# Transposing nearly every tile's gates by DMA, with three output buffers throughout and the last two tiles interleaved in column bands

## The chip, the core and the metric

The kernel runs on one core of one Trainium2 chip. The metric is the device time of one execution in microseconds (us). One execution was also taken by the hardware profiler; its rows are what the text reads. In the rows PE is TensorE, PEld its weight loads, DVE VectorE, ACT ScalarE, POOL GpSimd, and SP the sync engine, which here only issues DMAs. A "q" behind an engine is its instruction queue.

## What is computed

A dynamic 1x1 convolution, then a linear layer with a mixture of LoRA experts, and a residual:

```
h   = gelu(gelu(cond @ W0 + b0) @ W1 + b1)            # cond: 128 samples x 128
att = softmax(h @ W2 + b2)                            # 128 x 8
agg_w, agg_b = einsum('bk,koi->boi', att, weight), att @ bias_k
y   = einsum('boi,bih->boh', agg_w, x) + agg_b[:, :, None]    # x: 128 x 32 x 512, float32
base    = y @ W_base.T + b_base
weights = sparsemax(y @ W_router.T + b_router)        # 8 experts
hE      = einsum('bsd,edr->bser', y, lora_A)          # rank 16
out = x + base + einsum('bser,bse,ero->bso', hE, weights, lora_B)
```

## The kernel before

The 4096 rows of x are 32 tiles of 128 rows (four samples of 32 channels each); a tile stays in SBUF in `xs` and its result is added in place. Per tile t:

- **mix(t)** (PE, L519): four 128-column blocks of x times `mixm`, a block-diagonal matrix with the four samples' aggregated weights, give y transposed in PSUM (`ps_y`, two buffers). ScalarE rounds it to `y_hi` (L252), VectorE makes the rest `y_lo` (L389).
- **project(t)** (PE, L534): 24 matmuls of 324 columns. The 648 columns are two halves, each 256 of the base layer, 64 of lora_A and 4 of the router; hi and lo parts make three products for each of four row blocks. The result is in one of three output buffers of two PSUM banks each.
- **route(t)** (VectorE, L407 to L425): eight small operations for the sparsemax and the gates; the result `g` is 128 x 128.
- g has to be transposed. Tiles 0 to 7, 30 and 31 do it on PE (`transpose_g`, L540), and `hi_gT` copies it out (L266). Tiles 8 to 29 (`BY_DMA`) do it by DMA: ScalarE splits g into its 16-bit halves (`part_g`, L272), issues a DMA transpose (L274), and one tile later joins the halves (`join_g`, L279) and rounds them (`gT_hi`, L281). VectorE makes `gT_lo` (L399).
- **lora_out(t)** (PE, L545): six matmuls of 256 columns add the LoRA part onto the base columns. For a tile transposed on PE it lies in the next tile's projection behind matmul 20 (`LORA_AT`), for a DMA tile two tiles later behind matmul 14 (`LATE_LORA_AT`).
- **finish(t)** (VectorE, L432) adds the result onto `xs`; SP stores the tile. GpSimd's **residual(t)** has before that added two rows of biases to `xs` (L215, L218), the first of them, `ab_row`, made by ScalarE (L261).

The order on each engine is written out by hand, and semaphores that count tiles tie the engines. The aggregated weights of all samples lie in PSUM banks 4 and 5 (`ps_agg`). The blocks of `mixm` for tiles 8 to 31 are copied from there during tiles 0 to 3 (`lay_out_mix`, L287 on ScalarE and L369 on VectorE), so the third output buffer, which is those banks, is in use only from tile 8 on. SP issues all 32 loads ahead of the first store. The last tile (`LAST`, 31) is not projected as the others: 12 matmuls of 136 columns first make its small columns (lora_A and router, L593), then 24 matmuls of 256 columns its base columns (`base`, L601), with the transposes and LoRA groups of tiles 29 to 31 placed between them by hand; the last LoRA group is waited for half by half, and so are the last two adds (L469) and stores (L196).

## Time and profile before

| | |
|---|---|
| time, median of 3 runs | 184.89 us (184.65 to 184.94) |
| the profiled execution: its own time | 184.67 us |
| its span in the profile | 182.9 us |
| TensorE clock granted, mean | 0.999 of full speed |
| PE busy | 177.3 us, 97% of the span |
| VectorE, GpSimd, ScalarE busy | 111.6, 95.4, 78.6 us |

The span goes from the first to the last instruction; the time of an execution is some 1.8 us longer. Busy times are sums over the whole span and tell nothing of who waits for whom: for that the chain (followed back from the last instruction, at each step to what released it) and the timelines are read.

### The profile page before, as it was taken

How to read it: one execution, taken by the hardware profiler on the slowest of the kernel's cores; microseconds unless marked ns; L12 is line 12 of the kernel's file. 1: busy time of each engine (PE TensorE's matmuls, PEld its weight loads, DVE VectorE, ACT ScalarE, POOL GpSimd, SP SyncE). 2: the span in 40 equal slices, each digit the busy share in tenths (PEclk: the TensorE clock that was granted, in tenths of full speed). 3: DMA queues.
4: the chain of work that ended last, by engine and by line, in shares of the span. 5: the costliest groups of instructions: out<-in, count | busy, mean ns of one | idle time of the engine just before them, and what ended most of it. 6: DMA issues, size and time to landing. Idle time of an engine off the chain costs nothing.

```text
span 182.9 us, 3439 instructions
## 1 busy us (share of the span) xinstructions
PE 177.3 (97%) x1266; PEld 172.7 (94%) x1266; DVE 111.6 (61%) x386; ACT 78.6 (43%) x169; POOL 95.4 (52%) x81
## 2 busy tenths in 40 slices
PE   7899999999999999999999999999999999999983
PEld 6487999999999999999999999999999999999973
DVE  2588877776555466566555565666555565665591
ACT  3765555332323354454334553454334543553420
POOL 8595944455544345555444445555444445555380
PEclk9999999999999999999999999999999999999999
DMA  5999999311101202122221122122221121222204
GB/s 179 351 337 397 387 386 388 125 57 57 53 8 57 72 14 77 57 74 72 75 72 58 28 75 69 60 75 72 72 73 41 50 72 58 75 72 72 74 27 147
DMA packets 16880, 20.87 MB, mean 114 GB/s; under 512 B 7512, under 2 KB 8024, under 8 KB 16864
## 3 DMA queue, kind: packets, MB, share of 16 engines
q1 hardware_dynamic: 10528, 19.21, 29.0%
q10 hardware_dynamic: 6336, 1.44, 3.9%
q8 instruction: 10, 0.16, 0.4%
q14 instruction: 6, 0.05, 0.1%
HBM read 10.82 MB, written 8.39 MB: 105 GB/s over the span
## 4 chain that ended last, share of the span: by engine, by line
PE 94%; DVE 3%; ACT 1%; issue 0%; POOL 0%; DVEq 0%; POOLq 0%
PE ps_o L534 59%; PE ps_y L519 15%; PE ps_o L545 12%; PE ps_o L481 1%; PE ps_o L475 1%; PE ps_o L507 1%; PE ps_o L601 1%; ACT L299 1%; DVE gT_lo L399 1%; PE ps_o L560 1%; PE ps_o L515 1%; PE ps_o L540 0%; PE ps_y L489 0%; DVE g L425 0%; PE ps_y L492 0%
## 5 line engine op out<-in xcount | busy, mean ns | idle before, releaser
L215 POOL TENSOR_TENSOR xs<-xs,ab_row 128x512 f32<-128x512 f32 x32 | 40.9, 1278 | 73.7 <-ACT ab_row L261 73.7
L534 PE MATMUL ps_o<-proj_hi,y_hi 128*128 128x324 f32 x240 | 58.7, 326 | 0.0
L534 PE MATMUL ps_o<-proj_lo,y_hi 128*128 128x324 f32 x240 | 55.4, 312 | 0.0
L534 PE MATMUL ps_o<-proj_hi,y_lo 128*128 128x324 f32 x240 | 55.0, 310 | 0.0
L218 POOL TENSOR_TENSOR xs<-xs,b_base 128x512 f32<-128x512 f32 x32 | 41.6, 1300 | 4.6
L432 DVE TENSOR_TENSOR xs<-ps_o,xs 128x512 f32<-128x512 f32 x31 | 21.4, 692 | 32.1 <-PE ps_o L545 32.1
L534 PEld LDWEIGHTS ps_o<-proj_hi,y_lo 128*128 128x128 f32 x240 | 40.5, 188 | 0.0
L252 ACT CAST y_hi<-ps_y 128x512 fp32r<-128x512 f32 x31 | 18.2, 586 | 50.7 <-PE ps_y L519 50.6
L534 PEld LDWEIGHTS ps_o<-proj_lo,y_hi 128*128 128x128 f32 x240 | 39.6, 188 | 0.0
L534 PEld LDWEIGHTS ps_o<-proj_hi,y_hi 128*128 128x128 f32 x240 | 39.0, 189 | 0.1
L261 ACT ACTIVATE ab_row<-csum,abias 128x512 f32<-128x512 f32 x32 | 23.2, 726 | 28.2 <-issue 28.1
L519 PE MATMUL ps_y<-mixm,xs 128*128 128x128 f32 x248 | 32.7, 275 | 0.2 <-issue 0.2
L519 PEld LDWEIGHTS ps_y<-mixm,xs 128*128 128x128 f32 x248 | 31.2, 191 | 0.8 <-issue 0.6
L389 DVE TENSOR_TENSOR y_lo<-ps_y,y_hi 128x512 fp32r<-128x512 f32 x31 | 21.4, 690 | 0.4 <-ACT y_hi L252 0.4
L545 PE MATMUL ps_o<-lb_hi,gT_hi 128*128 128x256 f32 x64 | 18.1, 283 | 0.2 <-DVE gT_lo L399 0.2
L545 PE MATMUL ps_o<-lb_lo,gT_hi 128*128 128x256 f32 x64 | 18.0, 281 | 0.0
L545 PE MATMUL ps_o<-lb_hi,gT_lo 128*128 128x256 f32 x64 | 17.9, 279 | 0.0
L407 DVE TENSOR_TENSOR ps_o<-ps_o,zb 128x8 f32<-128x8 f32 x31 | 5.3, 172 | 18.1 <-PE ps_o L534 17.8
L545 PEld LDWEIGHTS ps_o<-lb_hi,gT_hi 128*128 128x128 f32 x64 | 12.1, 189 | 0.5 <-DVE gT_lo L399 0.4
L545 PEld LDWEIGHTS ps_o<-lb_hi,gT_lo 128*128 128x128 f32 x64 | 12.2, 190 | 0.0
L545 PEld LDWEIGHTS ps_o<-lb_lo,gT_hi 128*128 128x128 f32 x64 | 12.0, 188 | 0.0
L279 ACT COPY gT<-gT_parts 128x256 uint16<-128x256 uint16 x22 | 10.8, 490 | 0.1
(100 smaller groups left out, 165.3 us busy)
## 6 DMA issues: line engine op xcount, KB each, us to landing
xs<-x_in_dram SPq DMA_DIRECT2D x32, 256.0 KB, 8.9
out_dram<-xs SPq DMA_DIRECT2D x31, 256.0 KB, 2.0
proj_raw<-proj_dram SPq DMA_DIRECT2D x4, 388.0 KB, 4.2
gT_parts<-g_parts ACTq DMA_TRANSPOSE x22, 2.3
lb_raw<-lora_b_dram SPq DMA_DIRECT2D x1, 256.0 KB, 6.2
b_base<-b_row_dram SPq DMA_DIRECT2D x1, 256.0 KB, 7.2
out_dram<-xs SPq DMA_DIRECT2D x2, 128.0 KB, 1.8
cond_sb<-cond_dram SPq DMA_DIRECT2D x1, 205.0 KB, 2.6
```

Of the source, the lines that this page charges most:

```text
L215: nc.gpsimd.tensor_tensor(xs[:, t, :], xs[:, t, :], ab_row[:, t % 2, :], ALU.add).then_inc(x_ab_done, 1)
L218: nc.gpsimd.tensor_tensor(xs[:, t, :], xs[:, t, :], b_base[:, :], ALU.add).then_inc(x_sum_done, 1)
L252: nc.scalar.copy(y_hi[:, t % 2, :, :], ps_y(t % 2)).then_inc(y_hi_done, 1)
L261: nc.scalar.activation(ab_row[:, t % 2, :].rearrange("p (h n) -> p h n", h=2), csum[:, :, 0:BH], ACT.Copy, scale=abias[:, t, :]).then_inc( ...
L279: nc.scalar.copy(gT[:, p, :].bitcast(U16).rearrange("p (n h) -> p h n", h=2), gT_parts[:, p, :, :]).then_inc(joined, 1)
L299: nc.scalar.activation(warm[:, :], warm[:, :], ACT.Exp).then_inc(warmed, 1)
L389: nc.vector.tensor_tensor(y_lo[:, t % 2, :, :], ps_y(t % 2), y_hi[:, t % 2, :, :].bitcast(F32), ALU.subtract).then_inc(y_lo_done, 1)
L407: nc.vector.tensor_tensor(z.rearrange("p (h e) -> p h e", h=2), ps[:, :, HH:HH + EH], zb[:, t, :].rearrange("p (h e) -> p h e", h=2), ALU. ...
L432: nc.vector.tensor_tensor(xs[:, t, :].rearrange("p (h n) -> p h n", h=2), ps_out(t)[:, :, 0:BH], xs[:, t, :].rearrange("p (h n) -> p h n", ...
L519: return nc.tensor.matmul(ps[:, c, :], xs[:, t, c * P:(c + 1) * P], mixm[:, t, :], start=True, stop=True)
L534: mm = nc.tensor.matmul(ps_out(t)[:, h, 0:HALF], a[:, t % 2, c, :], b[:, c, h, :], start=(m < 2), stop=(m >= 6 * C - 2), skip_group_check= ...
L545: mm = nc.tensor.matmul(ps_out(t)[:, h, 0:BH], a[:, t % 2, :], b[:, h * BH:(h + 1) * BH], start=False, stop=(n == 2), skip_group_check=True)
```

## The change

- `BY_DMA` is tiles 0 to 27 instead of 8 to 29; tiles 28 to 31 are transposed on PE. LoRA groups of tiles 0 to 7 move to behind matmul 14 of two tiles later.
- The part of `ps_agg` for tiles 8 to 31 is copied flat to SBUF (`agg_late`), lower 64 partitions by ScalarE and upper 64 by VectorE, while tile 0 is handled; the copies into `mixm` read `agg_late` (`late_mix`). The output buffer of tile t is t mod 3 from the start; PE waits at tile 2 for both flat copies.
- Loads: tiles 0 to 5 ahead, then the load of tile t+6 ahead of the store of tile t.
- The projection's columns are put in another order, so that the small columns lie in the middle of the 648; PSUM and `csum` views follow (`ps_half`, `ps_base`, `ps_small`).
- The end: tile 31 is projected in two bands of 324 columns, the middle one (all small columns and 188 base columns) amid tile 30's projection and the outer one after it, 12 matmuls each. Tile 31's LoRA group is in the same bands. Tile 30 comes last, in two halves. The last stores are issued by SP and ScalarE; the outer band of tile 31 is two stores.

```diff
     EARLY = 8
+    AHEAD = 6
     LAST = TILES - 1
     TRANSPOSE_AT, LORA_AT, LATE_LORA_AT = 12, 20, 14
+
+
+    BY_DMA = range(TILES - 4)
+    SMALL = HALF - BH
+    QUARTER = HALF // 2
+    SIDE = QUARTER - SMALL
     BUFS = 3
-    BY_DMA = range(EARLY, TILES - 2)
...
-    def out_buffer(t):
-
-        return t % 2 if t < EARLY else (2, 0, 1)[(t - EARLY) % BUFS]
-
-    def last_in_buffer(t):
-        return max((u for u in range(t) if out_buffer(u) == out_buffer(t)), default=None)
...
-        xs = sb("xs", [P, TILES, D])
+        xs = sb("xs", [P, TILES + 1, D])
         mixm = sb("mixm", [P, TILES, P])
+        agg_late = sb("agg_late", [P, NG, B - SPT * EARLY])
...
+        def ps_half(t, h):
+            return ps_out(t)[:, h, SMALL * (1 - h):SMALL * (1 - h) + HALF]
+
+        def ps_base(t):
+            return ps_out(t)[:, :, SMALL:HALF]
+
+        def ps_small(t):
+            b = 2 * (t % BUFS) * 512 + HALF
+            return ps_o_flat[:, b:b + 2 * (512 - HALF)].rearrange("p (h n) -> p h n", h=2)[:, :, 0:SMALL]
+
         def ps_gT(t):
-            return ps_out(t)[:, 0, HALF:HALF + P]
+            return ps_out(t)[:, 1, HALF:HALF + P]
...
+        ps_mid_last, ps_outer_last = ps_out(LAST)[:, 0, 0:HALF], ps_out(LAST)[:, 1, 0:HALF]
+        ps_small_last = ps_mid_last[:, SIDE:SIDE + 2 * SMALL].rearrange("p (h n) -> p h n", h=2)
+        ps_mid_base = ps_out(LAST)[:, 0, 0:2 * (HALF - SIDE)].rearrange("p (h n) -> p h n", h=2)[:, :, 0:SIDE]
+        ps_outer_base = ps_outer_last.rearrange("p (h n) -> p h n", h=2)
...
+        def mid(row):
+
+            return row[:, QUARTER:QUARTER + 2 * SIDE].rearrange("p (h n) -> p h n", h=2)
+
+        def outer(row):
+
+            return row[:, 0:2 * (D - QUARTER)].rearrange("p (h n) -> p h n", h=2)[:, :, 0:QUARTER]
...
+        def late_mix(copy, j, s):
+
+            q = slice(CH * s, CH * s + CH)
+            return copy(mixm[q, EARLY:TILES, q].rearrange("p t (g j) -> p j t g", j=OG)[:, j],
+                        agg_late[CH * j:CH * j + CH].rearrange("p g (t s) -> p s t g", s=SPT)[:, s])
...
-            for t in range(3, TILES):
+            for t in range(3, AHEAD):
                 load(t)
-            for t in range(LAST):
+            for t in range(LAST - 1):
+                if t + AHEAD < TILES:
+                    load(t + AHEAD)
                 store(t)
-            for h in range(2):
-                sp.wait_ge(half_done, h + 1)
-                half = slice(h * BH, (h + 1) * BH)
-                sp.dma_start(out_t[LAST][:, half], xs[:, LAST, half]).then_inc(stored, 16)
-            sp.wait_ge(stored, 16 * (TILES + 1))
+            xs_last = xs[:, LAST:TILES + 1, :].rearrange("p t d -> p (t d)")
+            sp.wait_ge(mid_done, 1)
+            sp.dma_start(mid(out_t[LAST]), mid(xs_last)).then_inc(stored, 16)
+            sp.wait_ge(half_done, 1)
+            sp.dma_start(out_t[LAST - 1][:, 0:BH], xs[:, LAST - 1, 0:BH]).then_inc(stored, 16)
+            sp.wait_ge(stored, 16 * (TILES + 3))
...
+            late = slice(0, P // 2)
+            nc.scalar.copy(agg_late[late], ps_agg[late, :, SPT * EARLY:]).then_inc(agg_act, 1)
             act.wait_ge(mixm_zeroed, 2)
-            for t in range(TILES):
-                if t > 0 and t + 2 < TILES:
+            act.wait_ge(agg_act, 1)
+            for t in range(LAST - 1):
+                if t > 0:
                     hi_y(t + 2)
                 if t - 1 in BY_DMA:
                     join_g(t - 1)
                 if t in BY_DMA:
                     part_g(t)
-                elif t < LAST:
-                    hi_gT(t, ps_gT(t))
-                if t + 1 < TILES:
-                    scale_csum(t + 1)
+                scale_csum(t + 1)
+                if t not in BY_DMA:
+                    hi_gT(t, ps_gT(t), t + 1)
                 if t < 4:
-                    cp = lay_out_mix(slice(EARLY, TILES), quadrants[2 * t:2 * t + 2])
+                    for j, s in quadrants[2 * t:2 * t + 2]:
+                        cp = late_mix(nc.scalar.copy, j, s)
                     if t == 3:
                         cp.then_inc(mixm_act, 1)
-            hi_gT(LAST, ps_gT_last)
+            scale_csum(LAST)
+            hi_gT(LAST, ps_gT_last, LAST)
+            hi_gT(LAST - 1, ps_gT(LAST - 1), TILES)
+
+            row = out_t[LAST].rearrange("p (h n) -> p h n", h=2)
+            xs_last = xs[:, LAST:TILES + 1, :].rearrange("p t d -> p (t d)")
+            act.wait_ge(outer_done, 1)
+            act.dma_start(row[:, 0, 0:QUARTER], outer(xs_last)[:, 0]).then_inc(stored, 16)
+            act.dma_start(row[:, 1, BH - QUARTER:BH], outer(xs_last)[:, 1]).then_inc(stored, 16)
+            act.wait_ge(half_done, 2)
+            act.dma_start(out_t[LAST - 1][:, BH:D], xs[:, LAST - 1, BH:D]).then_inc(stored, 16)
...
             for t in range(LAST - 1):
-                route(t, ps_out(t)[:, :, BH:HALF], route_scratch(ps_out(t)[:, 1, :], HALF))
+                route(t, ps_small(t), route_scratch(ps_out(t)[:, 0, :], HALF + SMALL), t + 1)
                 if t == 0:
                     dve.wait_ge(lb_hi_done, 1)
-                    nc.vector.tensor_tensor(lb_lo[:, :], lb_raw[:, :], lb_hi[:, :].bitcast(F32),
+                    nc.vector.tensor_tensor(lb_lo[:, 0:D], lb_raw[:, :], lb_hi[:, 0:D].bitcast(F32),
                                             ALU.subtract).then_inc(lb_lo_done, 1)
-                elif t + 2 < TILES:
+                else:
                     lo_y(t + 2)
+                if t - 1 in BY_DMA:
+                    lo_gT(t - 1, gT[:, (t - 1) % 2, :], t)
                 if t not in BY_DMA:
-                    lo_gT(t, ps_gT(t))
-                if t - 1 in BY_DMA:
-                    lo_gT(t - 1, gT[:, (t - 1) % 2, :])
+                    lo_gT(t, ps_gT(t), t + 1)
                 if t == 0:
                     lo_y(2)
+                    late = slice(P // 2, P)
+                    nc.vector.tensor_copy(agg_late[late], ps_agg[late, :, SPT * EARLY:]).then_inc(agg_dve, 1)
                     dve.wait_ge(mixm_zeroed, 2)
-                if t < 4:
-                    cp = lay_out_mix(slice(EARLY, TILES), quadrants[2 * t:2 * t + 2])
-                    if t == 3:
+                    dve.wait_ge(agg_dve, 1)
+                elif t <= 4:
+                    for j, s in quadrants[2 * t - 2:2 * t]:
+                        cp = late_mix(nc.vector.tensor_copy, j, s)
+                    if t == 4:
                         cp.then_inc(mixm_dve, 1)
+                if t == LAST - 2:
+                    route(LAST, ps_small_last, route_scratch(ps_scratch_last, HALF), LAST)
+                if t - 1 in BY_DMA:
+                    finish(t - 1)
                 if t not in BY_DMA:
                     finish(t)
-                if t - 1 in BY_DMA:
-                    finish(t - 1)
-            route(LAST - 1, ps_out(LAST - 1)[:, :, BH:HALF], route_scratch(ps_out(LAST - 1)[:, 1, :], HALF))
-            lo_gT(LAST - 2, gT[:, (LAST - 2) % 2, :])
-            route(LAST, ps_small_last, route_scratch(ps_y_all[:, LAST % 2, :], 384),
-                  in_gap=lambda: lo_gT(LAST - 1, ps_gT(LAST - 1)))
-            finish(LAST - 2)
-            lo_gT(LAST, ps_gT_last)
-            finish(LAST - 1)
+            lo_gT(LAST, ps_gT_last, LAST)
+            route(LAST - 1, ps_small(LAST - 1), route_scratch(ps_out(LAST - 1)[:, 0, :], HALF + SMALL), TILES)
+            xs_last = xs[:, LAST:TILES + 1, :].rearrange("p t d -> p (t d)")
             dve.wait_ge(x_sum_done, TILES)
+            dve.wait_ge(mid_mm, 1)
+            nc.vector.tensor_tensor(mid(xs_last), ps_mid_base, mid(xs_last), ALU.add).then_inc(mid_done, 1)
+            lo_gT(LAST - 1, ps_gT(LAST - 1), TILES)
+            dve.wait_ge(outer_mm, 1)
+            nc.vector.tensor_tensor(outer(xs_last), ps_outer_base, outer(xs_last), ALU.add).then_inc(outer_done, 1)
             for h in range(2):
                 dve.wait_ge(half_mm, h + 1)
-                xh = xs[:, LAST, h * BH:(h + 1) * BH]
-                nc.vector.tensor_tensor(xh, ps_base_last[:, h, 0:BH], xh, ALU.add).then_inc(half_done, 1)
+                xh = xs[:, LAST - 1, h * BH:(h + 1) * BH]
+                nc.vector.tensor_tensor(xh, ps_base(LAST - 1)[:, h], xh, ALU.add).then_inc(half_done, 1)
...
-            for t in range(1, LAST):
+            for t in range(1, LAST - 1):
                 pe.wait_ge(y_lo_done, t)
                 if t == 1:
                     pe.wait_ge(csum_small_done, 1)
                     pe.wait_ge(csum_base_done, 1)
-                if last_in_buffer(t) is not None:
-                    pe.wait_ge(out_done, last_in_buffer(t) + 1)
+                if t == 2:
+                    pe.wait_ge(agg_act, 1)
+                    pe.wait_ge(agg_dve, 1)
+                if t >= BUFS:
+                    pe.wait_ge(out_done, t - BUFS + 1)
+                project(t, 0, TRANSPOSE_AT)
                 if t - 1 not in BY_DMA:
-                    project(t, 0, TRANSPOSE_AT)
-                    transpose_g(t - 1, ps_gT(t - 1))
-                    project(t, TRANSPOSE_AT, LORA_AT)
-                    if t == 1:
-                        pe.wait_ge(lb_lo_done, 1)
+                    transpose_g(t - 1, ps_gT(t - 1), t)
+                project(t, TRANSPOSE_AT, LATE_LORA_AT)
+                if t == 2:
+                    pe.wait_ge(lb_lo_done, 1)
+                if t - 2 in BY_DMA:
+                    lora_out(t - 2)
+                project(t, LATE_LORA_AT, LORA_AT)
+                if t - 1 not in BY_DMA:
                     lora_out(t - 1)
-                    project(t, LORA_AT, 6 * C).then_inc(proj_mm, 1)
-                else:
-                    project(t, 0, LATE_LORA_AT)
-                    if t - 2 in BY_DMA:
-                        lora_out(t - 2)
-                    project(t, LATE_LORA_AT, 6 * C).then_inc(proj_mm, 1)
+                project(t, LORA_AT, 6 * C).then_inc(proj_mm, 1)
                 if t + 2 == EARLY:
                     pe.wait_ge(mixm_act, 2)
                     pe.wait_ge(mixm_dve, 2)
-                if t + 2 < TILES:
-                    mix(t + 2)
-
+                mix(t + 2)
+
+            pe.wait_ge(y_lo_done, LAST - 1)
+            pe.wait_ge(out_done, LAST - BUFS)
+            project(LAST - 1, 0, 3 * C)
+            transpose_g(LAST - 2, ps_gT(LAST - 2), LAST - 1)
+
+            def project_last(cols, ps, first, last):
+                for m in range(first, last):
+                    c, (a, b) = m // 3, ((y_hi, proj_hi), (y_hi, proj_lo), (y_lo, proj_hi))[m % 3]
+                    quarters = b[:, c, :, :].rearrange("p h n -> p (h n)").rearrange("p (q n) -> p q n", q=4)
+                    mm = nc.tensor.matmul(ps, a[:, LAST % 2, c, :], quarters[:, cols, :], start=(m == 0),
+                                          stop=(m == 3 * C - 1), skip_group_check=True)
+                return mm
+
+            def lora_last(ps, cols):
+                for n, (a, b) in enumerate(((gT_hi, lb_hi), (gT_hi, lb_lo), (gT_lo, lb_hi))):
+                    mm = nc.tensor.matmul(ps, a[:, LAST % 2, :], cols(b), start=False, stop=(n == 2), skip_group_check=True)
+                return mm
+
+            MID, OUTER = slice(1, 3), slice(0, 4, 3)
             pe.wait_ge(y_lo_done, LAST)
-            for m in range(3 * C):
-                c, (a, b) = m // 3, ((y_hi, proj_hi), (y_hi, proj_lo), (y_lo, proj_hi))[m % 3]
-                mm = nc.tensor.matmul(ps_small_last, a[:, LAST % 2, c, :], b[:, c, :, BH:HALF],
-                                      start=(m == 0), stop=(m == 3 * C - 1))
-            mm.then_inc(proj_mm, 1)
-
-            def base(first, last):
-                for m in range(first, last):
-                    c, n, h = m // 6, m % 6 // 2, m % 2
-                    a, b = ((y_hi, proj_hi), (y_hi, proj_lo), (y_lo, proj_hi))[n]
-                    nc.tensor.matmul(ps_base_last[:, h, 0:BH], a[:, LAST % 2, c, :], b[:, c, h, 0:BH],
-                                     start=(m < 2), stop=(m >= 6 * C - 2), skip_group_check=True)
-
-            pe.wait_ge(out_done, last_in_buffer(LAST) + 1)
-            base(0, 2)
-            transpose_g(LAST - 1, ps_gT(LAST - 1))
-            base(2, 6)
+            pe.wait_ge(out_done, LAST - BUFS + 1)
+            project_last(MID, ps_mid_last, 0, 3 * C).then_inc(proj_mm, 1)
             lora_out(LAST - 2)
-            base(6, 9)
-            transpose_g(LAST, ps_gT_last, start=True)
-            lora_out(LAST - 1)
-            base(9, 6 * C)
+            project(LAST - 1, 3 * C, LORA_AT)
+            transpose_g(LAST, ps_gT_last, LAST, start=True)
+            project(LAST - 1, LORA_AT, 6 * C).then_inc(proj_mm, 1)
+            project_last(OUTER, ps_outer_last, 0, 2)
+            pe.wait_ge(gT_lo_done, LAST)
+            lora_last(ps_mid_base, mid).then_inc(mid_mm, 1)
+            project_last(OUTER, ps_outer_last, 2, 10)
+            transpose_g(LAST - 1, ps_gT(LAST - 1), TILES)
+            project_last(OUTER, ps_outer_last, 10, 3 * C)
+            lora_last(ps_outer_base, outer).then_inc(outer_mm, 1)
             pe.wait_ge(gT_lo_done, TILES)
             for h in range(2):
-                lora_half(LAST, h).then_inc(half_mm, 1)
+                lora_half(LAST - 1, h).then_inc(half_mm, 1)
...
-    proj = np.concatenate([wbT, la, wrT], axis=2).reshape(D, -1)
+    halves = [np.concatenate([wbT[:, 0], la[:, 0], wrT[:, 0]], axis=1), np.concatenate([la[:, 1], wrT[:, 1], wbT[:, 1]], axis=1)]
+    proj = np.concatenate(halves, axis=1)
```

## Rows read from the trace of the kernel before

**Rows 1.** The page: span, PE and DMA rates (GB/s in 40 equal slices).

```profile
span 182.9 us, 3439 instructions
...
PE 177.3 (97%) x1266; PEld 172.7 (94%) x1266; DVE 111.6 (61%) x386; ACT 78.6 (43%) x169; POOL 95.4 (52%) x81
...
GB/s 179 351 337 397 387 386 388 125 57 57 53 8 57 72 14 77 57 74 72 75 72 58 28 75 69 60 75 72 72 73 41 50 72 58 75 72 72 74 27 147
```

**Rows 2.** The chain that ended last, in order of time: start us, us, what.

```profile
17.75 1.78 PE ps_o L534 x12
...
22.14 0.89 PE ps_y L519 x8
...
59.15 0.89 PE ps_y L519 x8
...
66.57 0.79 PE ps_o L545 x6
...
170.13 0.70 PE ps_o L545 x6
```

**Rows 3.** Timelines in a steady tile: start us, us, engine line.

```profile
163.40 0.49 ACT L279 COPY gT<-gT_parts 128x256 uint16<-128x256 uint16 x1
163.92 0.30 ACT L281 CAST gT_hi<-gT 128x128 fp32r<-128x128 f32 x1
...
164.56 1.18 ACTq L274 DMA_TRANSPOSE gT_parts<-g_parts  x1
165.79 0.73 ACT L261 ACTIVATE ab_row<-csum,abias 128x512 f32<-128x512 f32 x1 [1.26 <-issue]
...
164.25 0.29 DVE L399 TENSOR_TENSOR gT_lo<-gT,gT_hi 128x128 fp32r<-128x128 f32 x1
...
162.90 1.30 POOL L218 TENSOR_TENSOR xs<-xs,b_base 128x512 f32<-128x512 f32 x1
```

**Rows 4.** DMA issues of the page: engine, count, us from issue to landing.

```profile
gT_parts<-g_parts ACTq DMA_TRANSPOSE x22, 2.3
```

**Rows 5.** Timelines of ACT and DVE where tile 0 is routed.

```profile
18.27 0.62 ACT L319 CAST lb_hi<-lb_raw 128x512 fp32r<-128x512 f32 x1
...
20.52 0.98 ACT L287 COPY mixm<-ps_o 32x192 f32<-32x192 f32 x2
...
18.77 0.29 DVE L425 TENSOR_TENSOR g<-hb,ps_o 128x128 f32<-128x128 f32 x1
```

**Rows 6.** Groups by form, ACT and DVE: count | busy us, mean ns.

```profile
L313 ACT COPY csum<-ps_o 128x512 f32<-128x512 f32 x1 | 0.6, 592 | 0.0
...
L382 DVE COPY v<-ps_o 128x324 f32<-128x324 f32 x1 | 0.5, 496 | 0.0
```

**Rows 7.** Timelines of DVE and GpSimd at the old change-over.

```profile
65.88 0.47 DVE L399 TENSOR_TENSOR gT_lo<-gT,gT_hi 128x128 fp32r<-128x128 f32 x1
...
64.90 1.30 POOL L218 TENSOR_TENSOR xs<-xs,b_base 128x512 f32<-128x512 f32 x1
```

**Rows 8.** Timeline of PE, the twelve last 136-column matmuls.

```profile
172.24 0.27 PE L593 MATMUL ps_y<-proj_lo,y_hi 128*128 128x136 f32 x1
...
173.35 0.28 PE L593 MATMUL ps_y<-proj_hi,y_lo 128*128 128x136 f32 x1
```

**Rows 9.** The chain again, the end.

```profile
172.37 0.17 DVE ps_o L407
...
173.96 1.02 DVE gT_lo L399
...
177.63 1.76 PE ps_o L601 x15
```

**Rows 10.** Timelines of PE, DVE and SP at the very end.

```profile
179.81 0.28 PE L545 MATMUL ps_o<-lb_hi,gT_lo 128*128 128x256 f32 x1
...
179.85 0.76 DVE L469 TENSOR_TENSOR xs<-ps_o,xs 128x256 f32<-128x256 f32 x2 [1.42 <-PE ps_o L545]
...
180.30 0.81 SPq L196 DMA_DIRECT2D out_dram<-xs  x2
```

More of the change, by code:

```diff
@@ L65, in adaln_ffn_program @@
         lb_raw = sb("lb_raw", [P, D])
-        lb_hi = sb("lb_hi", [P, D], F32R)
-        lb_lo = sb("lb_lo", [P, D], F32R)
-        csum = sb("csum", [P, 2, HALF])
+        lb_hi = sb("lb_hi", [P, 2 * D], F32R)
+        lb_lo = sb("lb_lo", [P, 2 * D], F32R)
+        csum_all = sb("csum", [P, 2 * (HALF + SMALL)])
         ones = sb("ones", [P, P])
@@ L145, in adaln_ffn_program @@
         agg_mm, mixm_zeroed, mixm_act, mixm_dve = (sem(n) for n in ("agg_mm", "mixm_zeroed", "mixm_act", "mixm_dve"))
+        agg_act, agg_dve = sem("agg_act"), sem("agg_dve")
         proj_hi_done = [sem(f"proj_hi_done{c}") for c in range(C)]
@@ L260, in scale_csum, with hi_gT @@
                     act.wait_ge(x_ab_done, t - 1)
[L261 removed]
+                nc.scalar.activation(ab_row[:, t % 2, :].rearrange("p (h n) -> p h n", h=2), csum_base,
                                      ACT.Copy, scale=abias[:, t, :]).then_inc(ab_row_done, 1)
[L264 to L265 removed]
+            def hi_gT(t, ps, count):
+                act.wait_ge(gT_mm, count - len(BY_DMA))
                 nc.scalar.copy(gT_hi[:, t % 2, :], ps).then_inc(gT_hi_done, 1)
             def part_g(t):
[L270 removed]
+                p, n = t % 2, t - BY_DMA[0] + 1
                 act.wait_ge(g_done, t + 1)
@@ L312, in _ @@
             act.wait_ge(csum_small_done, 1)
-            nc.scalar.copy(csum[:, :, 0:BH], ps_csum[:, :, 0:BH]).then_inc(csum_base_done, 1)
+            nc.scalar.copy(csum_base, ps_csum_base).then_inc(csum_base_done, 1)
             act.wait_ge(abias_done, SPT)
@@ L318, in _ @@
             act.wait_ge(lb_in, 16)
-            nc.scalar.copy(lb_hi[:, :], lb_raw[:, :]).then_inc(lb_hi_done, 1)
+            nc.scalar.copy(lb_hi[:, 0:D], lb_raw[:, :]).then_inc(lb_hi_done, 1)
+            late = slice(0, P // 2)
+            nc.scalar.copy(agg_late[late], ps_agg[late, :, SPT * EARLY:]).then_inc(agg_act, 1)
             act.wait_ge(mixm_zeroed, 2)
-            for t in range(TILES):
-                if t > 0 and t + 2 < TILES:
+            act.wait_ge(agg_act, 1)
+            for t in range(LAST - 1):
+                if t > 0:
                     hi_y(t + 2)
@@ L533, in project, with transpose_g @@
                         pe.wait_ge(proj_lo_done[c], 1)
-                    mm = nc.tensor.matmul(ps_out(t)[:, h, 0:HALF], a[:, t % 2, c, :], b[:, c, h, :],
+                    mm = nc.tensor.matmul(ps_half(t, h), a[:, t % 2, c, :], b[:, c, h, :],
                                           start=(m < 2), stop=(m >= 6 * C - 2), skip_group_check=True)
                 return mm
-            def transpose_g(t, ps, start=False):
-                pe.wait_ge(g_done, t + 1)
+            def transpose_g(t, ps, count, start=False):
+                pe.wait_ge(g_done, count)
                 nc.tensor.matmul(ps, g[:, t % 2, :], ident, is_transpose=True, start=start, stop=True,
@@ L544, in lora_half @@
                 for n, (a, b) in enumerate(((gT_hi, lb_hi), (gT_hi, lb_lo), (gT_lo, lb_hi))):
-                    mm = nc.tensor.matmul(ps_out(t)[:, h, 0:BH], a[:, t % 2, :], b[:, h * BH:(h + 1) * BH],
+                    mm = nc.tensor.matmul(ps_base(t)[:, h], a[:, t % 2, :], b[:, h * BH:(h + 1) * BH],
                                           start=False, stop=(n == 2), skip_group_check=True)
@@ L559, in _ @@
             for h in range(2):
-                mm = nc.tensor.matmul(ps_out(0)[:, h, 0:HALF], mixm[:, 0, :], v0[:, h, :], start=True, stop=True,
+                mm = nc.tensor.matmul(ps_half(0, h), mixm[:, 0, :], v0[:, h, :], start=True, stop=True,
                                       skip_group_check=True)
```

45 lines of the change are left out of this document (22 added, 23 removed).

## The prediction

> **What bounds the kernel now.** I read the page first, then the chain of waits, then the timelines of the two places that the change rebuilds. The page says that TensorE (PE) is busy for 97% of the span of 182.9 us [rows 1]. The chain makes that exact: from 17.75 us until tile 30's projection is done it never leaves PE. One tile is 24 projection matmuls of 324 columns (12 of them take 1.78 us, so 0.149 us each), six LoRA matmuls (0.70 us) and eight mix instructions (0.89 us) [rows 2]. Starts of the mix are 5.29 us apart while tiles 0 to 7 are transposed on PE (22.14 to 59.15 us is seven tiles). Later the LoRA groups start 5.18 us apart (66.57 to 170.13 us is twenty), 5.17 without the 0.09 us by which the first is longer; the difference of 0.11 us is the one transpose instruction [rows 2]. So only three things can shorten the run: fewer PE instructions, fewer columns-plus-overhead on PE, or less PE idling; in this trace that idling is in the tail. ScalarE, VectorE, GpSimd and the DMAs matter only where they hold PE up.
>
> **Part 1, six PE transposes fewer.** Before, 10 tiles are transposed on PE (0 to 7, 30, 31); after, 4 (28 to 31). Early: 8 x 0.11 = 0.88 us off the path. At the old change-over one LoRA group takes 0.79 instead of 0.70 us [rows 2]: its `gT_lo` took 0.47 us [rows 7] instead of 0.29 [rows 3]. That goes too: 0.09 us. Tiles 28 and 29 get their transposes back: 0.22 us, booked in part 4.
>
> **Part 2, what the early DMA transposes ask of ScalarE.** A steady DMA tile, with S the start of its projection (162.88 us), shows ScalarE's round: `y_hi` first, join of the previous tile from S+0.52 to S+1.34, split (`g_parts`) in the 0.4 us up to S+1.68, the issue of the transpose (1.18 us, during which ScalarE runs nothing), `ab_row` from S+2.91 to S+3.64 [rows 3]. The transpose lands 2.3 us after its issue begins [rows 4]: S+3.98, 1.7 us before the next join would start. In tiles 0 to 3 two late copies (0.98 us per pair [rows 5]) come behind `ab_row`: S+4.7, inside the 5.17 us. They now read SBUF instead of PSUM; no row has that source. Bounds: a pair between 0.8 us (two of the splits, which read SBUF) and 1.2 us (two of the 512-element copies of rows 6); I take 1.05, nearest the same shape. Only above 1.5 us would it delay the next `y_hi`. So from the second early tile on ScalarE keeps up.
>
> The first one does not. Walk it:
> - `g` of tile 0 is ready at 19.06 us, `lb_hi` ends at 18.89 [rows 5]. The new flat copy of 64 partitions x 768 elements comes in between. ScalarE took 0.59 us for 512 elements of PSUM [rows 6], so at most 0.89 us; I take 0.8, as part of it is fixed: until about 19.65. VectorE took 0.50 us for 324 [rows 6], so at most 1.18; I take 1.0, behind `lb_lo` and `y_lo` of tile 2: until about 21.3.
> - Split 19.65 to 20.05, issue to 21.25 (landing at 22.4), `ab_row` 1 until 22.0, first pair of late copies until 23.05.
> - PE, without transpose and LoRA in tile 1, ends 24 matmuls at 17.75 + 3.58 = 21.33 and the mix at 22.22. Both flat copies are done by then, so PE's new waits (`agg_act`, `agg_dve`) cost nothing; the margin is 0.9 us on VectorE's side. The first LoRA group is due after 14 matmuls, at 24.30.
> - ScalarE reads that mix only at 23.05 (0.8 us late), joins from 23.55, and has `gT_hi` at 24.37.
> - `gT_lo` of a DMA tile has both inputs in SBUF. GpSimd's residual of tile 1 starts when `ab_row` 1 is there, 22.15, and its two adds end at 24.85 (1.28 and 1.30 us, 0.14 between them). The trace shows what such a meeting costs: the operation at 65.88 us took 0.47 us and ended just after GpSimd's add (64.90 to 66.20) [rows 7], and one in the tail took 1.02 us of the chain [rows 9], against 0.29 in the steady tile [rows 3]. So `gT_lo` 0 runs from 24.85 to 25.15.
> - The LoRA group starts at about 25.2: **PE stalls 0.9 us once.** With no meeting on the port it would be 0.45; with copies at the cheap ends, 0; with dear ends 1.3. I take 0.9, from the nearest rows.
>
> The Trainium skill (SBUF — State Buffer, Who interferes with whom) says that a VectorE instruction with two SBUF inputs and a GpSimd instruction that reads SBUF exclude each other for a whole instruction. By that rule, with which the two long rows agree, the stall is 0.9 us. The same section says that a VectorE copy from SBUF to SBUF can take both ports and shut GpSimd out. That speaks against the change, since eight late copies per engine pass to such a form. Here they would lie at S+1.7 to S+2.7, while GpSimd is idle from S+1.32 [rows 3] until `ab_row` comes, so the sum is the same by it.
>
> After the stall everything shifts together and tile 2 has its slack again: ScalarE's `y_hi` is on time (27.7 against 28.4 us), `gT_lo` is needed at S+2.08 and is there at S+1.67 [rows 3].
>
> **Part 3, edits priced at nothing.** Three output buffers throughout: PE waits for `out_done` of three tiles back. A DMA tile's LoRA ends at S+2.8 of the projection two tiles on (170.13 + 0.70 against 168.05, one period behind 162.88), its add some 0.8 us later, S+3.6 [rows 2, 10], and the buffer is wanted at S+5.17: 1.6 us of cover, without which PE would idle by the lack in each tile. The rearranged projection columns and PSUM offsets keep each matmul at 324 columns. Paced loads: load t+6 goes out behind store t-1, at about S+4, and its data moves around the next S; 256 KB move at some 390 GB/s in 0.7 us (the peak of the page's GB/s line is 397 [rows 1]), the transposed data before S+3.98. They don't meet; and tile t+6 is mixed some 17 us after its issue, more than twenty times as long as its data move. SP's order puts the store of t behind one more issue (some 0.4 us, half of the 0.81 in rows 10), which nobody waits for. The start up to 17.75 us stays: PE waits there for VectorE's copies, which the diff leaves.
>
> **Part 4, the end.** Before, the last tile is 12 matmuls of 136 columns 0.111 us apart (1.34 us in all) [rows 8] and 24 of 256 columns (15 take 1.76 us, 0.117 each, 2.82) [rows 9]: 4.16 us. After, 24 of 324 columns: 3.58, 0.58 less. Its LoRA becomes 3 of 188 columns (between the 0.111 and 0.117 of its neighbours) and 3 of 324 (0.149): 0.79 instead of 0.70, 0.09 more. Two more transposes: 0.22 more. Net work: 0.27 us less.
>
> Idle time: before, from S=162.88 PE's work is two projections 7.16, a mix 0.89, last tile 4.16, five LoRA groups 3.5, two transposes 0.22: 15.93 us, while the last add pair ends at 180.61, S+17.73 [rows 10]; less the 0.52 us of adds behind PE's end (180.09), PE took 17.21, 1.28 more than its work. The chain leaves PE there: for route 30, for `gT_lo` 29 (the 1.02 us one) and for route 31 behind it [rows 9]. After, with S the start of projection 29:
> - projection 29 with transpose 28 and LoRA 27 and 28 ends at 5.07, the mix at 5.96; 12 matmuls of tile 30 and transpose 29 end at 7.86. `y_lo` 31 follows route 29 (5.2 to 7.1, it was held by finish 28) and is ready at 7.8: no wait or 0.1.
> - middle band to 9.65, LoRA 29 to 10.35, 8 matmuls to 11.54. Route 31 starts at 9.8 and takes 1.6 (172.37 to 173.96 [rows 9]): `g` 31 at 11.4, just in time. Transpose 31, 4 matmuls: 12.25; 2 outer: 12.55. `gT_lo` 31 at 12.45: no wait.
> - LoRA middle to 12.9, 8 outer to 14.08. Route 30 runs 12.4 to 14.0: transpose 30 waits at most 0.1 to 0.2. Outer ends 14.5, its LoRA 14.95, `gT_lo` 30 at 15.0, so LoRA 30 runs 15.05 to 15.75 (records to 15.9).
> - VectorE: outer add 15.15 to 15.65, two half adds to 16.38. GpSimd's last residual ends at 12.9: out of the way.
>
> So the last add ends at S+16.4 instead of S+17.73: 1.35 us earlier. Behind it, before: 2.29 us to the end of the span, with the second store issued 0.1 us late behind the first (0.81 us for two [rows 10]). After, the last store is ScalarE's third; two outer stores issued at 15.65 block it until 16.5: 0.15 us late, and four transfers instead of two finish together. I take 2.36 us behind the last add. The end gains 1.28 us; bounds: 0.5, if both just-in-time routes cost 0.3 each and the small stores 0.2, and 1.6, if none waits.
>
> **Sum.** Against the profiled execution, 184.67 us (span 182.9 and 1.77 around it): -0.88 -0.09 +0.9 -1.28 = -1.35, 183.3. That execution lies 0.22 us under the median of the runs shown, 184.89, so the forecast is 184.89 - 1.35 = 183.5 us.
>
> **Rivals.**
> - *No first stall* (0.2). If ScalarE's copy and late pair are at their cheap ends, the join comes 0.5 us earlier, but it still meets GpSimd's add; both have to fall away. Then 182.6 us.
> - *The end gives half* (0.17). Transposes 31 and 30 both hang on a route finished in the same 0.1 us. Each 0.3 us of lateness there, and stores that queue, leave 0.5 to 0.7 us of gain: 184.2 us. For it: the old tail lost 1.28 us in just such places.
> - *ScalarE overloaded in tiles 0 to 3* (0.1). If a late pair costs over 1.5 us, each of the next three tiles is late by the excess; at 1.8 us each, three times 0.3: 184.4 us. Against it: 0.98 us now.
> - *Slower: transposes land late behind paced loads* (0.05). Deciding point: a landing has 1.7 us before the join and `gT_lo` another 0.4 before PE. A transfer of 256 KB holds the engines 0.7 us, so even store and load together (1.4 us) are hidden. Were each landing 2.3 us late, 28 tiles would lose 0.2 us each: 184.89 - 1.35 + 5.6 = 189.1 us. At 2.16 us late it is already 0.3 us slower than before.
> - *No change* (0.03): the early gain eaten as forecast, the end as before: 184.8.
>
> **Numbers.** The forecast has 0.45, with 183.1 to 183.9 as its own range; the others as given. About 0.2% (0.37 us) is what a measurement of this kernel can tell from no change. Faster: forecast, no first stall, half the end and most of the ScalarE rival, 0.88; same 0.07; slower 0.05. The range 182.3 to 184.5 takes in the first three rivals, down to a free first tile with the end's best bound, and leaves 0.1 to 0.15 outside.
>
> **What would show it.** Seven mixes 5.17 us apart before 60 us, with one longer step at the first LoRA group and VectorE's `gT_lo` as releaser (over 0.5 us long); PE starting projection 29 within 0.3 us of 162.8; no wait on the loads; in the tail 24 matmuls 0.149 us apart and the last add near 179.2 us. I am wrong if the first stall is absent or repeats in each early tile, or if transposes 31 and 30 wait over 0.3 us.

## The result and the profile after

The changed kernel takes 184.24 us (median of 9 runs, 184.10 to 184.78) against 184.89 us before (9 runs, 184.65 to 185.78): ratio 0.9966, 95% interval 0.9953 to 0.998. It is faster by about 0.65 us. That is inside the wide range given (182.3 to 184.5), outside the forecast's own (183.1 to 183.9), and less than half of the 1.4 us that was forecast.

The page of the profile after (its own execution: 184.21 us), the lines that answer to [rows 1]:

```profile
span 182.3 us, 3428 instructions
...
PE 175.9 (96%) x1248; PEld 171.4 (94%) x1248; DVE 111.9 (61%) x388; ACT 84.9 (47%) x182; POOL 95.5 (52%) x81
...
GB/s 172 362 328 74 18 14 131 116 129 135 99 102 93 112 129 120 129 131 117 94 99 97 129 124 124 129 129 100 102 80 126 133 117 129 76 72 58 58 61 115
```

PE is busy 1.4 us less and the span is only 0.6 us shorter: PE idles more. The GB/s line shows the pacing: the burst ends after 14 us instead of 32. Where the idling is, the chain says, which now leaves PE after 17.8 us (start us, us, what):

```profile
17.82 0.59 ACT y_hi L292
18.41 0.52 ACT lb_hi L359
18.93 0.70 ACT agg_late L361
...
20.13 1.27 ACTq L314
...
21.45 0.72 ACT ab_row L301
22.17 0.44 ACT mixm L196
...
22.62 0.56 ACT mixm L196
...
23.19 0.59 ACT y_hi L292
...
24.20 0.31 ACT gT_hi L321
...
24.53 0.67 DVE gT_lo L452
...
25.33 0.95 PE ps_o L603 x6
...
28.66 2.08 PE ps_o L592 x14
...
163.27 1.80 PE ps_o L592 x12
```

This is the walk of the prediction's part 2, link by link: flat copy, split and issue of the transpose, `ab_row`, two late copies, `y_hi` of tile 3 (0.9 us late), join, and a `gT_lo` of 0.66 us. GpSimd beside it:

```profile
22.31 1.29 POOL L255 TENSOR_TENSOR xs<-xs,ab_row 128x512 f32<-128x512 f32 x1 [1.44 <-PE ps_y L577]
23.75 1.28 POOL L258 TENSOR_TENSOR xs<-xs,b_base 128x512 f32<-128x512 f32 x1
```

GpSimd's second add ends at 25.03, `gT_lo` at 25.19 and the LoRA group starts at 25.33. From 28.66 on the period is 5.177 us (163.27 - 28.66 over 26 tiles), against 5.17 in [rows 2]. In the tail the last add and the stores, timelines of DVE, ScalarE and SP, answering to [rows 10]:

```profile
178.93 0.77 DVE L527 TENSOR_TENSOR xs<-ps_o,xs 128x256 f32<-128x256 f32 x2
...
178.91 0.35 ACTq L386 DMA_DIRECT2D out_dram<-xs  x1
179.29 0.45 ACTq L387 DMA_DIRECT2D out_dram<-xs  x1
179.78 0.46 ACTq L389 DMA_DIRECT2D out_dram<-xs  x1
...
179.38 0.33 SPq L236 DMA_DIRECT2D out_dram<-xs  x1
```

The last add ends at 179.70, 16.43 us behind the start of projection 29; before it was 17.73. Then 2.60 us pass to the end of the span, before 2.29.

So the spans differ in four places: the start of projection 1 (17.75 before, 17.80 after) +0.05, which is within the scatter of single executions (e12 below starts it at 18.08); from there to projection 29 (145.13 before, 145.47 after) +0.34; to the last add -1.30; behind it +0.31. Together -0.60. The early transposes, meant to be shorter work for PE, gave nothing; the end gave all.

### The profile page after: what moved, and what is told of

The parts are those of the page before. It is cut to its first block, busy times and chain, and to the rows that moved or that the text cites. A ratio compares the mean times of both kernels' runs of the same rounds, so it can differ in the third digit from the quotient of the medians.

```text
span 182.3 us, 3428 instructions
## 1 busy us (share of the span) xinstructions
PE 175.9 (96%) x1248; PEld 171.4 (94%) x1248; DVE 111.9 (61%) x388; ACT 84.9 (47%) x182; POOL 95.5 (52%) x81
## 4 chain that ended last, share of the span: by engine, by line
PE 92%; ACT 4%; DVE 1%; ACTq 1%; issue 0%; POOL 0%; POOLq 0%
PE ps_o L592 56%; PE ps_y L577 15%; PE ps_o L603 12%; PE ps_o L658 2%; PE ps_o L539 1%; PE ps_o L533 1%; PE ps_o L565 1%; ACT L339 1%; ACTq L314 1%; ACT y_hi L292 1%; PE ps_o L618 1%; PE ps_o L573 1%; ACT mixm L196 1%; PE ps_o L664 0%; PE ps_y L547 0%
## 5 line engine op out<-in xcount | busy, mean ns | idle before, releaser
L592 PE MATMUL ps_o<-proj_hi,y_hi 128*128 128x324 f32 x240 | 58.0, 323 | 0.0
L483 DVE TENSOR_TENSOR xs<-ps_o,xs 128x512 f32<-128x512 f32 x30 | 20.7, 691 | 31.5 <-PE ps_o L603 31.5
L603 PE MATMUL ps_o<-lb_hi,gT_hi 128*128 128x256 f32 x62 | 17.6, 284 | 1.0 <-DVE gT_lo L452 1.0
L603 PE MATMUL ps_o<-lb_lo,gT_hi 128*128 128x256 f32 x62 | 17.4, 281 | 0.0
L319 ACT COPY gT<-gT_parts 128x256 uint16<-128x256 uint16 x28 | 13.8, 493 | 0.0
L603 PEld LDWEIGHTS ps_o<-lb_hi,gT_lo 128*128 128x128 f32 x62 | 11.6, 188 | 0.0
```

Of the source, the lines that this page charges most:

```text
L319: nc.scalar.copy(gT[:, p, :].bitcast(U16).rearrange("p (n h) -> p h n", h=2), gT_parts[:, p, :, :]).then_inc(joined, 1)
L483: nc.vector.tensor_tensor(xs[:, t, :].rearrange("p (h n) -> p h n", h=2), ps_base(t), xs[:, t, :].rearrange("p (h n) -> p h n", h=2), ALU. ...
L592: mm = nc.tensor.matmul(ps_half(t, h), a[:, t % 2, c, :], b[:, c, h, :], start=(m < 2), stop=(m >= 6 * C - 2), skip_group_check=True)
L603: mm = nc.tensor.matmul(ps_base(t)[:, h], a[:, t % 2, :], b[:, h * BH:(h + 1) * BH], start=False, stop=(n == 2), skip_group_check=True)
```

## The experiments

Medians in us; "before" is the kernel before, run on the same chip in the same batch. e1 to e4, e5 to e8 and e9 to e12 are three batches on three chips, and the changed kernel was measured apart from them, so runs of different batches are better compared by their ratios than by their medians.

| run | median | before | ratio (95%) |
|---|---|---|---|
| e1 late copies one tile later | 183.16 | 184.98 | 0.9904 (0.9884 to 0.9923) |
| e2 GpSimd waits | 184.48 | 184.98 | 0.9970 (0.9956 to 0.9984) |
| e3 both | 183.66 | 184.98 | 0.9931 (0.9913 to 0.9949) |
| e4 tile 0 on PE | 184.12 | 184.98 | 0.9949 (0.9931 to 0.9966) |
| e5 e1 + short memset | 183.07 | 184.84 | 0.9900 (0.9887 to 0.9914) |
| e6 e1 unpaced | 189.97 | 184.84 | 1.0274 (1.0259 to 1.0289) |
| e7 e1 without outer stores | 183.01 | 184.84 | 0.9897 (0.9881 to 0.9913) |
| e8 e1 + split outer stores | 182.90 | 184.84 | 0.9897 (0.9880 to 0.9913) |
| e9 e1 + long memset | 183.63 | 184.96 | 0.9929 (0.9913 to 0.9946) |
| e10 new end only | 183.99 | 184.96 | 0.9959 (0.9945 to 0.9974) |
| e11 e8, 12 loads ahead | 183.11 | 184.96 | 0.9897 (0.9877 to 0.9917) |

**e1, late copies of ScalarE in tiles 1 to 4.**

```diff
-                if t < 4:
-                    for j, s in quadrants[2 * t:2 * t + 2]:
+                if 1 <= t <= 4:
+                    for j, s in quadrants[2 * t - 2:2 * t]:
```

> The changed kernel with ScalarE's late copies moved from tiles 0 to 3 to tiles 1 to 4, as VectorE's are. In the changed kernel the first LoRA group starts at 25.33 us and is due at 24.27. Theory A (the port: gT_lo of tile 0 has both inputs in SBUF and has to wait for GpSimd's second residual add of tile 1, which ends at 25.03): y_hi comes 0.9 us earlier, but route of tile 1 and y_lo of tile 3 keep VectorE until 23.9 and then gT_lo waits for 25.03 all the same: LoRA at 25.3 to 25.4, time the same within 0.1 us. Theory B (ScalarE's queue alone makes the stall): gT_lo ends at 24.2 and the LoRA group starts at 24.3 to 24.4, 0.9 to 1.0 us faster than the changed kernel, 1.6 us faster than before.

Theory B came in: 1.8 us faster than before. Yet the meeting on the port didn't vanish, it changed sides. Timelines of ScalarE, DVE and GpSimd in e1:

```profile
23.31 0.30 ACT L321 CAST gT_hi<-gT 128x128 fp32r<-128x128 f32 x1
...
23.76 0.28 DVE L452 TENSOR_TENSOR gT_lo<-gT,gT_hi 128x128 fp32r<-128x128 f32 x1
24.07 1.66 DVE L196 COPY mixm<-agg_late 32x192 f32<-32x192 f32 x2
...
22.34 1.30 POOL L255 TENSOR_TENSOR xs<-xs,ab_row 128x512 f32<-128x512 f32 x1 [1.44 <-PE ps_y L577]
23.79 1.39 POOL L258 TENSOR_TENSOR xs<-xs,b_base 128x512 f32<-128x512 f32 x1
```

The LoRA group starts at 24.35 us in e1's chain. `gT_lo` starts in the gap between GpSimd's two adds (23.64 to 23.79), and now GpSimd's second add is the longer one (1.39 us). The pair of VectorE's late copies takes 1.66 us there, and 0.67 in the changed kernel: it ends 0.55 us behind GpSimd's add (25.18), so here the copies seem to have waited for the port (in e5 and e9 they take 1.66 us too and end 0.56 us behind the add). The add of tile 0's result behind them is late by that: its LoRA group is through at 25.14 and it runs from 25.74 to 26.43. That cost PE nothing, since route 2 could not start before 26.64 and projection 3, which needs tile 0's buffer, starts at 27.53.

**e2, GpSimd's residual 1 behind `gT_lo` 0; e3, both edits.**

```diff
                 pool.wait_ge(ab_row_done, t + 1)
+                if t == 1:
+                    pool.wait_ge(gT_lo_done, 1)
```

> The changed kernel with one wait more: GpSimd starts the residual of tile 1 only when gT_lo of tile 0 is done. ScalarE's order as in the changed kernel, so gT_hi is there at 24.50. Theory A (the port has 0.37 us of the stall): gT_lo takes 0.29 instead of 0.66 us, LoRA starts at 24.95; then the residual of tile 2 ends near 30.2 and gT_lo of tile 1 meets it, 0.1 to 0.3 us of a new stall: net 0.1 to 0.35 us faster than the changed kernel. Theory B (queue alone): gT_lo is as long as before and the time is the same.

> Both edits together: late copies one tile later and GpSimd's residual of tile 1 behind gT_lo of tile 0. Theory A (queue and port each hold the first LoRA group, and either alone is enough for it): gT_lo of tile 0 runs 23.9 to 24.2, LoRA starts at 24.3 to 24.4 without a stall. GpSimd is then late by one tile: its residual of tile 2 ends near 29.6, gT_lo of tile 1 waits for it and ends at 29.9 against 29.6 due: 0.3 to 0.4 us of stall there. Net 0.8 to 0.9 us faster than the changed kernel. Theory B (queue alone): as in the run with the shift alone.

In e2 `gT_lo` 0 takes 0.29 us as forecast, but GpSimd, a tile late, then holds the next one. Timelines of DVE and GpSimd in e2:

```profile
29.88 0.91 DVE L454 TENSOR_TENSOR gT_lo<-gT,gT_hi 128x128 fp32r<-128x128 f32 x1
...
29.35 1.29 POOL L260 TENSOR_TENSOR xs<-xs,b_base 128x512 f32<-128x512 f32 x1
```

The net is nothing: 184.48 against 184.24 us, ratios 0.9970 and 0.9966. e3 has no stall at tile 0 and one at tile 1 (the same 0.91 us `gT_lo`): 0.5 us behind e1, 0.6 ahead of the changed kernel, where 0.8 to 0.9 was expected. Theory A was right on the steps of both runs and too hopeful on both nets.

**e4, tile 0 transposed on PE** (`BY_DMA = range(1, TILES - 4)`, with `hi_gT` of tile 0 ahead of `ab_row` and PE's wait for `lb_lo` in tile 1; e10 has the last two edits as well).

> The changed kernel with tile 0 transposed on PE as before (tiles 1 to 27 by DMA), so the late transpose of tile 0 is gone and with it both causes. One PE transpose more (0.11 us). If the 1.24 us by which tile 3 starts late in the changed kernel all hang on tile 0's DMA transpose: projection of tile 3 starts at 27.5 to 27.6 instead of 28.66, and the kernel is 1.1 us faster than the changed one. If instead ScalarE's load in tiles 0 to 3 (late copies beside splits and joins) is the cause, the stall moves to tile 1's LoRA group and the time stays within 0.3 us of the changed kernel.

The second reading, in part: the stall moved to tile 1, whose LoRA group starts at 30.09 us and takes 0.99, behind a `gT_lo` of 0.53 us that meets GpSimd again. The time is 0.12 us under the changed kernel's by medians and 0.3 us by the ratios, whose intervals overlap. So tile 0's transpose as such does not make the stall. That ScalarE's late copies alone make it is not shown here, for a second cause came in. Timelines of ScalarE and DVE in e4:

```profile
24.54 0.41 ACT L312 COPY g_parts<-g 128x256 uint16<-128x256 uint16 x1 [0.54 <-DVE g L478]
...
22.32 0.69 DVE L485 TENSOR_TENSOR xs<-ps_o,xs 128x512 f32<-128x512 f32 x1
...
24.22 0.29 DVE L478 TENSOR_TENSOR g<-hb,ps_o 128x128 f32<-128x128 f32 x1
```

VectorE adds tile 0's result ahead of route 1 here, behind its flat copy, so `g` of tile 1 is there only at 24.51 (changed kernel: 23.21), and ScalarE waits for it. The late copies then come behind it and make `y_hi` late once more.

**e5 and e9, a VectorE memset ahead of `gT_lo` 0, 128x128 and 128x512.**

```diff
+                if t == 1:
+                    nc.vector.memset(filler[:, :], 0.0)
                 if t - 1 in BY_DMA:
                     lo_gT(t - 1, gT[:, (t - 1) % 2, :], t)
```

> The kernel with the late copies one tile later (183.16 us; its gT_lo of tile 0 runs from 23.76 us, in the gap between GpSimd's two adds of residual 1, 22.34 to 23.64 and 23.79 on), plus one VectorE memset of 128x128 on an unused tile just ahead of gT_lo of tile 0, 0.15 us of work. Theory A (the port goes to whoever asks first, for a whole instruction): gT_lo now asks at 23.9, behind the start of the second add, and is held until that ends, 25.1; it ends at 25.4, the LoRA group starts at 25.5 to 25.6 and the kernel is 1.1 to 1.3 us slower than without the memset. Theory B (no port conflict in this place, only ScalarE's queue mattered): gT_lo ends 0.15 us later, at 24.2, inside what LoRA can take: within 0.2 us.

> As the run with the short memset, with 128x512 elements, some 0.55 us of work, ahead of gT_lo of tile 0. The short one (0.17 us) left gT_lo starting 0.12 us behind the recorded start of GpSimd's second add, which it still overtook. Theory A (the port is taken for a whole instruction, a little behind GpSimd's recorded start): gT_lo now asks 0.5 us behind that start and is held until the add ends: over 0.6 us long, LoRA about 1.1 us late, the kernel 1.0 to 1.2 us slower than without a memset (183.16 us). Theory B (only VectorE's own lateness counts): gT_lo takes 0.29 us, LoRA starts 0.4 to 0.5 us late, the kernel is that much slower.

Theory A fell in this form, both times. Timelines of ScalarE, DVE and GpSimd in e5, then in e9:

```profile
23.45 0.30 ACT L322 CAST gT_hi<-gT 128x128 fp32r<-128x128 f32 x1
...
23.96 0.17 DVE L496 MEMSET filler<- 128x128 f32 x1
24.04 0.23 DVE L453 TENSOR_TENSOR gT_lo<-gT,gT_hi 128x128 fp32r<-128x128 f32 x1
...
23.92 1.48 POOL L259 TENSOR_TENSOR xs<-xs,b_base 128x512 f32<-128x512 f32 x1
```

```profile
23.66 0.30 ACT L322 CAST gT_hi<-gT 128x128 fp32r<-128x128 f32 x1
...
24.24 0.48 DVE L496 MEMSET filler<- 128x512 f32 x1
24.64 0.23 DVE L453 TENSOR_TENSOR gT_lo<-gT,gT_hi 128x128 fp32r<-128x128 f32 x1
...
24.12 1.88 POOL L259 TENSOR_TENSOR xs<-xs,b_base 128x512 f32<-128x512 f32 x1
```

`gT_lo` starts 0.12 and 0.52 us behind the recorded start of GpSimd's add and isn't held. GpSimd's add is: 1.39, 1.48 and 1.88 us in e1, e5 and e9, ending 1.13 to 1.14 us behind `gT_lo` each time. So recorded starts don't tell who has the port. In the runs of the changed kernel's family another instant goes with the outcome: `gT_hi`, on which `gT_lo` waits, ended ahead of the start of GpSimd's second add where `gT_lo` won (e5: 23.75 against 23.92; e1: 23.61 against 23.79; e9: 23.96 against 24.12) and behind it where it lost (changed kernel: 24.50 against 23.75). But it does not decide alone, as the tail of the kernel before shows (timelines of ScalarE, DVE and GpSimd; the 1.02 us of [rows 9]):

```profile
172.58 0.30 ACT L281 CAST gT_hi<-gT 128x128 fp32r<-128x128 f32 x1
...
173.67 0.29 DVE L425 TENSOR_TENSOR g<-hb,ps_o 128x128 f32<-128x128 f32 x1
173.88 1.10 DVE L399 TENSOR_TENSOR gT_lo<-gT,gT_hi 128x128 fp32r<-128x128 f32 x1
...
173.55 1.28 POOL L218 TENSOR_TENSOR xs<-xs,b_base 128x512 f32<-128x512 f32 x1
```

`gT_hi` had ended at 172.88, 0.67 us ahead of the add, and `gT_lo` lost all the same. The instruction ahead of it, `g`, had not started when the add did; in e1 the one ahead of it, `y_lo`, was running. That `gT_lo` claims the port once its wait is met and the instruction ahead of it runs fits e1, the changed kernel and this row. In e5 and e9 the memset ahead of it starts 0.04 and 0.12 us behind the add's recorded start, so there either `gT_lo` claimed the port from further back or the memset held it first. No run takes that apart, and the rule stays open. The long memset cost 0.5 us, VectorE's own lateness.

**e6, all loads ahead of the first store; e11, 12 ahead** (`AHEAD = TILES`, and `AHEAD = 12` on e8).

> The kernel with the late copies one tile later, with all 32 loads issued ahead of the first store, as before the change. Theory A (pacing is needed: in the kernel before the loads keep the engines full until about 32 us, and the transposes of tiles 0 to 2 would have to land among them): landing of the first transposes takes 3 to 4 us instead of 2.3, tile 0's join starts 0.5 to 1.3 us late, PE stalls by as much and more if gT_lo then meets a GpSimd add; 0.5 to 1.5 us slower. Theory B (the loads are priced at nothing either way; ScalarE's queue gets its share): landing stays at 2.3 to 2.7 us and the time is the same within 0.2 us.

> The kernel with late copies one tile later and the outer stores split (182.90 us), with 12 loads instead of 6 ahead of the first paced one. Their data are in by about 16 us, before the first transpose is issued near 20 us. Theory A (unpaced loads hurt because their data and the transposes share the DMA engines at the same time): landing 2.3 to 2.5 us, the same time within 0.2 us. Theory B (any deep backlog of loads, or a load issued between, holds transposes up): landing over 3 us for the first ones, 0.5 us or more slower.

Pacing is what the early transposes live on. e6 is 6.8 us slower than e1 and slower than before. Its chain:

```profile
20.65 7.12 DMA gT_parts<-g_parts
...
28.93 6.10 DMA gT_parts<-g_parts
...
36.24 0.99 PE ps_o L603 x6
```

Two landings of 7.1 and 6.1 us instead of 2.3; the third was issued at 36.2 us, with the loads through, and the next join found it landed. The loss was more than four times the upper end of theory A. A second effect lies inside it: PE, idle for 4.23 us at the first landing, came back at a granted clock of 0.50 (1.2 GHz) from 29 to 32 us, with 324-column matmuls 0.27 us apart instead of 0.149. By their spacing that is about 1.4 us of PE's time (an estimate from these rows), but it lies inside the wait for the second landing, on which PE still idled 0.36 us. In e11 the 12 loads are in before the first transpose goes out: landings 2.3 to 2.4 us, the time within 0.2 us of e8. So it is loads still in flight or queued when the transposes go out that hurt, not the number issued ahead; these two runs don't part in flight from queued.

**e7 and e8, the stores at the end.** e7 leaves out both outer stores; e8 has SP issue one of them:

```diff
+            sp.wait_ge(outer_done, 1)
+            sp.dma_start(row[:, 0, 0:QUARTER], outer(xs_last)[:, 0]).then_inc(stored, 16)
             sp.wait_ge(half_done, 1)
```

> The kernel with the late copies one tile later, without the two stores of tile 31's outer band (these output columns are left unwritten). In the changed kernel 2.60 us lie between the end of the last add and the end of the span, in the kernel with later copies 2.50, before 2.29. Theory A (the two outer stores, issued by ScalarE just ahead of the last one, cost this): 2.2 to 2.3 us behind the last add, 0.2 to 0.4 us faster. Theory B (a store issued by ScalarE ends later than one by SP, or it is scatter): 2.5 to 2.6 stays.

> The kernel with the late copies one tile later, one of the two outer stores issued by SP ahead of its half store, so that ScalarE's last store goes out as soon as the last add is done. The bytes are the same. Theory A (issue and order in ScalarE's queue cost the 0.2 to 0.3 us): 2.3 us behind the last add, 0.2 us faster. Theory B (the amount to be moved at the end sets it: 422 KB instead of 256): 2.45 to 2.6 us, same within 0.1.

The time behind the last add, read as the span less the end of L527's (or its like) records: 2.60 in the changed kernel, 2.50 in e1, 2.20 in e7, 2.28 in e8, 2.38 in e11. In e1 and e8 the last add and ScalarE's last store, timelines of DVE and ScalarE:

```profile
177.82 0.78 DVE L527 TENSOR_TENSOR xs<-ps_o,xs 128x256 f32<-128x256 f32 x2
...
178.66 0.46 ACTq L389 DMA_DIRECT2D out_dram<-xs  x1
```

```profile
177.94 0.78 DVE L529 TENSOR_TENSOR xs<-ps_o,xs 128x256 f32<-128x256 f32 x2
...
178.75 0.34 ACTq L391 DMA_DIRECT2D out_dram<-xs  x1
```

The same bytes issued evenly from two queues take hardly longer than without the outer stores. That speaks for theory A in both runs: order and issue on ScalarE's queue, whose last store takes 0.46 us to issue behind two others and 0.34 behind one. Each figure is from one execution, though, and e8 and e11, alike here, differ by 0.10. The times don't confirm it: 0.15 and 0.26 us under e1 by medians, 0.13 by the ratios, which is less than the intervals tell apart.

**e10, early tiles on PE** (`BY_DMA = range(EARLY, TILES - 4)`), and e12, the kernel before once more.

> The changed kernel with tiles 0 to 7 transposed on PE as before (tiles 8 to 27 by DMA), so that only the new end, the three buffers and the paced loads are left of the change. Theory A (the new end gives 1.3 us at the last add and loses 0.2 to 0.3 behind it, the early DMA transposes as made lost 0.3 to 0.4 us net): 1.0 us faster than before, 183.8 to 183.9 us, and 0.3 to 0.4 faster than the changed kernel. Theory B (the early part gives 0.9 and the end nothing): the time of before, 184.7 to 184.9.

> The kernel before, unchanged, profiled once more, to see how far single executions scatter at the start and behind the last add. If the 2.29 us behind the last add are typical of it: 2.2 to 2.4 again; if they are scatter: 2.4 to 2.6, as in the changed kernels with two outer stores on ScalarE. Projection of tile 1 starts at 17.75 us, give or take 0.4.

e10 is 0.76 us faster than before by its ratio, 0.97 by medians, and 0.13 and 0.25 ahead of the whole change. From projection 1 to projection 29 it takes 145.12 us (18.04 to 163.16), e12 145.12 (18.08 to 163.20), the changed kernel 145.47 and e1 144.34 (17.81 to 162.15). That gives the early part, by one execution of each: worth -0.78 us when ScalarE is not late, +0.35 as it was made. e12 (184.99 us, one execution) has 2.27 us behind the last add, so 2.29 repeats; its projection 1 starts 0.33 us later than in the profile used for the prediction, so a single execution scatters by that at the start.

e8, at 182.90 us, beats both kernels (e1, e5 and e7 are not told from it).

## Why the prediction was wrong in size

- *Six transposes fewer, and the change-over.* Forecast -0.97 us up to projection 29; without a stall (e1) it is -0.78. Some LoRA groups still take 0.74 to 0.79 us instead of 0.70.
- *The first stall: the step that failed most.* The mechanism was the forecast one, link by link, and `ab_row` 1, the copies and `gT_hi` came within 0.2 us of their forecast instants. Its size was not: the LoRA group started at 25.33 (25.2 forecast), and took 0.95 us instead of the 0.70 that was booked, as it does in e9 and e4 behind a stall, so tile 3 starts 1.24 us late instead of 0.9. Against e1, whose own first group takes 0.79 us, that is 1.13 us. With the 0.19 us that the point above lacks, the early part came to +0.34 us, where -0.07 was forecast.
- *What makes the stall.* The prediction split it in ScalarE's lateness (0.45) and the port (0.45) and held that both have to fall away. Moving ScalarE's copies alone ended it (e1): `gT_hi` is then there ahead of GpSimd's second add, and `gT_lo` wins the port. The rival "no first stall", 182.6 us, lay 0.5 us low (e1: 183.16), and its way in was argued wrong.
- *Paced loads at nothing.* Right as a cost, wrong as a reading. The prediction gave them no part in the sum, though without them the early transposes cost 6.8 us (e6). The slower rival stood on the same mechanism, with its deciding point near 2.2 us of lateness; e6's first landing was 4.8 us late.
- *The end up to the last add.* Right: -1.35 forecast, -1.30 found; S+16.43 against S+16.38, transposes 31 and 30 without a wait over 0.1 us.
- *Behind the last add.* Forecast 2.36, found 2.60. The stores' late issue was costed at 0.15 us, but it was 0.08; each transfer landed later instead (2.2 us for ScalarE's last, 1.8 before). e7 and e8 point to ScalarE's two small stores ahead of it.

- *The rivals.* 184.24 us is the number of "The end gives half" (184.2), but that rival had the place wrong: the end gave its 1.30 us and the early part lost what was to come. ScalarE was not overloaded either: a late pair took 1.10 us, under the 1.5 that this rival needed.

The mis-sized terms: early part +0.41, start +0.05 (within scatter), tail +0.05, behind +0.24 us, which takes -1.35 to the -0.60 of the two spans.
